# Layer 0's opening: the rows of ones by stack slot, constants' products on TensorE, the second batch's sums on GpSimd

**Trace summary.** How to read it: one execution, slowest core, us unless ns; L and a number is a source line. 1 busy time by engine, 2 the same in 40 slices (tenths; PEclk the granted TensorE clock), 3 DMA queues, 4 the chain that set the end, 5 groups by cost and what they waited for, 6 DMA issues and landing times.

```text
span 1396.4 us, 22515 instructions
## 1 busy us (share of the span) xinstructions
PE 1288.5 (92%) x6455; PEld 905.9 (65%) x6455; DVE 873.5 (63%) x2641; ACT 781.0 (56%) x1915; POOL 404.9 (29%) x515
## 2 busy tenths in 40 slices
PE   8989999888799998999999999999999978999993
PEld 7533443335467776678777777777777755677772
DVE  7668878845643365775676567766666755433555
ACT  5257776654423445766666666666666643266552
POOL 3132423101455544200010124001500151455553
PEclk8569999998899999999999999999999997999997
DMA  9361616215114542145000001000100019555763
GB/s 247 70 150 28 131 49 145 80 36 230 54 62 139 162 145 89 58 149 154 20 1 16 1 20 43 1 16 1 61 1 16 1 55 382 174 156 157 216 199 126
DMA packets 77719, 134.08 MB, mean 96 GB/s; under 512 B 12104, under 2 KB 51024, under 8 KB 76120
## 3 DMA queue, kind: packets, MB, share of 16 engines
q1 hardware_dynamic: 62448, 92.85, 21.9%
q0 software_dynamic: 13904, 37.89, 9.2%
q10 hardware_dynamic: 1248, 1.90, 0.4%
HBM read 77.03 MB, written 60.00 MB: 98 GB/s over the span
## 4 chain that ended last, share of the span: by engine, by line
PE 67%; DVE 13%; issue 6%; DMA 5%; ACT 5%; POOL 3%; SPq 0%; DVEq 0%; ACTq 0%; POOLq 0%
PE psum L127 8%; PE psum L2196 8%; PE psum L129 8%; PE psum L128 8%; PE psum L2857 6%; PE psum L2730 4%; PE psum L2903 4%; PE psum L2167 4%; PE psum L962 4%; PE psum L992 3%; PE psum L2764 2%; PE psum L886 2%; DVE psum L2131 2%; PE psum L2826 1%; DMA results<-r_fin,r_to 1%
## 5 line engine op out<-in xcount | busy, mean ns | idle before, releaser
L898 DVE TENSOR_REDUCE a_nmax<-psum 128x2 f32<-128x1024 f32 x128 | 155.7, 1218 | 56.1 <-PE psum L886 54.9
L2142 ACT ACTIVATE a_spare<-psum,a_nmax 128x128 f32<-128x128 f32 (+3 forms) x256 | 134.9, 527 | 94.8 <-DVE a_nmax L2131 84.9
L977 ACT ACTIVATE a_et<-psum 128x512 f32<-128x512 f32 x256 | 139.1, 595 | 74.8 <-PE psum L962 71.6
L2196 PE MATMUL psum<-a_et,a_v 128*128 128x512 f32 (+3 forms) x512 | 170.0, 434 | 1.7 <-DVE a_ctx L2213 1.5
L2926 POOL DMA_INDIRECT results<-r_fin,r_to x134 | 134.4, 1003 | 123.2 <-ACT r_fin L2918 58.7
L2131 DVE CUSTOM_DVE_ANT_0 psum<-psum,a_spare 128x128 f32<-128x128 f32 (+3 forms) x256 | 127.0, 496 | 61.8 <-PE psum L129 55.5
L2857 PE MATMUL psum<-m_w,m_xT 128*128 x536 | 150.4, 403 | 0.0
L2176 ACT ACTIVATE a_et<-psum 128x128 f32<-128x128 f32 (+3 forms) x256 | 111.3, 435 | 43.0 <-PE psum L2167 40.2
L127 PE MATMUL psum<-a_kT,a_q 128*128 128x128 f32 (+3 forms) x256 | 118.3, 462 | 1.4 <-ACT a_spare L2142 1.3
L962 PE MATMUL psum<-a_stk 52*128 52x512 f32 x256 | 108.4, 494 | 8.9 <-ACT a_et L977 7.8
L2167 PE MATMUL psum<-ident,a_spare 128*128 128x128 f32 x640 | 113.0, 274 | 1.9 <-DVE a_spare L2155 1.8
(11 more groups left out here) (346 smaller groups left out, 2950.0 us busy)
## 6 DMA issues: line engine op xcount, KB each, us to landing
r_xs<-slots SPq DMA_DIRECT2D x134, 129.0 KB, 2.4
slots<-empty SPq DMA_DIRECT2D x12, 1290.0 KB, 6.5
m_w<-in_experts SPq DMA_DIRECT2D x16, 768.0 KB, 14.3
stacks<-a_qk SPq DMA_DIRECT2D x32, 256.0 KB, 3.8
a_stk<-stacks POOLq DMA_DIRECT2D x28, 256.0 KB, 4.6
r_shared_hid<-results SPq DMA_DIRECT2D x12, 512.0 KB, 4.5
m_w<-in_experts SPq DMA_DIRECT2D x4, 1216.0 KB, 14.3
a_stk<-stacks POOLq DMA_DIRECT2D x35, 128.0 KB, 4.9
```

The lines of the kernel that those rows point to most:

```text
L898: dve.tensor_reduce(nmax[:, G % 2, qt, 2 * p:2 * p + 2], psum[:, n:n + 2, :], AX.X, ALU.max, negate=True).then_inc(s_max.sem, 1)
L977: act.activation(et[:, n % NET, 2 * p + hh, :], psum[:, 4 + hh, :], ACT.Exp).then_inc(s_e.sem, 1)
L2142: act.activation(e[:, u % NE, 0:W], psum[:, n, 0:W], ACT.Exp, bias=nmax[:, u % NE, :], scale=-1.0, accum_out=rsum[:, u % NE, :]).then_inc( ...
L2196: mm = pe.matmul(psum[:, n, kt * P:S], v[:, b % 2, kt, h // HPG1 * HD1:(h // HPG1 + 1) * HD1], queries(i, kt), start=(kt == 0), stop=(kt = ...
```

**Old kernel.**

| what | before |
|---|---|
| median of 3 runs | 1389.71 us |
| the profiled execution, its own time | 1397.82 us |
| its span | 1396.4 us |
| TensorE busy over the span | 92% |
| VectorE, ScalarE, GpSimd busy | 63%, 56%, 29% |
| chain that ended last, TensorE's share | 67% |
| first scores start | at 34.84 us |
| first turned scores start | at 62.80 us |
| mean of one maximum of VectorE (L898) | 1.218 us |
| products for scores (L886), first steps, each pair busy | 0.79 us |

**Task.**

```python
h = _layernorm(x, axis=-1) * (1 + ca) + sa          # sa, ca, ga from silu(c) @ wmod
q = proj(h, wq, bq); k = proj(h, wk, bk); v = proj(h, wv, bv)
q, k = rope(q, k)                                    # even columns turned, odd columns kept
scores = einsum('bhqd,bhkd->bhqk', q, k) / sqrt(hd)
ctx = einsum('bhqk,bhkd->bhqd', softmax(scores), v)
x = x + ga * (ctx @ wo.T + bo)
...                                                  # mixture of experts, then layer 1
```

**Change tried.** The rows of ones of `stk` were filled by two transfers for all three slots, early in the opening. Now they are filled slot by slot: slot 0 after the first stacks are asked for, slots 1 and 2 in steps 11 and 14; TensorE waits for a slot's ones at the slot's first turned scores. Products of constants (`tensor_fill`, fp32r, 512 columns, into a bank nobody reads) stand between the products of the modulation, in place of the four `tensor_warm` products ahead of the scores (which were 256 columns of fp32), and in steps 12 to 15. The rope sums of batch 1 go from VectorE in steps 16 and 18 to GpSimd in steps 9 and 10; the halves, the writes to DRAM and the stack's loads follow sooner, the loads on SyncE's queue and no longer on GpSimd's.

```diff
-def tensor_modulation(k, l, part, outs, w, bank, bank_free):
+def tensor_modulation(k, l, part, outs, w, bank, bank_free, between=None):
...
             mm = pe.matmul(ps[:, m, :], w[i][:, c:c + P], k.silu_c[:, l, i, :], start=(i == 0), stop=(i == KT - 1))
+        if between is not None and m % 2:
+            between()
...
-        s_ones = k.sem("dma_ones")
-        for row in (48, 112):
-            pool.dma_start(stk[row:row + 4, 1].rearrange("p a b c -> p (a b c)"),
-                           ins["ones"].bitcast(F32R)).then_inc(s_ones.sem, 16)
-            ones_in = s_ones.up(16)
+        s_ones, ones_in = k.sem("dma_ones"), {}
+
+        def gpsimd_ones(slot):
+
+            done = (s_ones, s_first, s_stk[2])[slot]
+            for row in (48, 112):
+                pool.dma_start(stk[row:row + 4, 1, slot].rearrange("p b c -> p (b c)"),
+                               ins["ones"].bitcast(F32R)).then_inc(done.sem, 16)
+                ones_in[slot] = done.up(16)
...
+        def tensor_fill(n, bank):
+
+            if bank == FILL_BANK and g.free.get(bank):
+                pe.wait_ge(*g.free[bank])
+            for _ in range(n):
+                mm = pe.matmul(psum[:, bank, :], ident_r[:, :], w_hi[:, 0:S], start=True, stop=True)
+            mm.then_inc(s_fill.sem, 1)
+            s_fill.up()
...
-            if u == 0:
-                pe.wait_ge(*ones_in)
+            if r == 0 and G < 2 * NH and G % 2 == 0:
+                pe.wait_ge(*ones_in[G // 2])
...
+        gpsimd_ones(0)
         for i in range(2):
             gpsimd_stack(1, i)
...
-        modulated = tensor_modulation(k, 0, 1, outs[1], wmod[1], MOD_BANK, g.free[MOD_BANK])
+        modulated = tensor_modulation(k, 0, 1, outs[1], wmod[1], MOD_BANK, g.free[MOD_BANK],
+                                      lambda: tensor_fill(1, FILL_BANK))
...
-        tensor_warm(4, WARM_BANK)
+        tensor_fill(8, FILL_BANK)
...
-        FIRST_V, FIRST_SUM, FIRST_HALVES, FIRST_MOD, GATES_AT = (8, 10), (16, 18), (17, 19), 14, 39
+        FIRST_V, FIRST_SUM, FIRST_HI, FIRST_LO, FIRST_TO, FIRST_STACK = (8, 10), (9, 10), (12, 14), (13, 17), (16, 19), (19, 22)
+        FIRST_MOD, GATES_AT, FILLS = 14, 39, {12: 4, 13: 1, 14: 1, 15: 1}
...
+            if s in FILLS:
+                pe.wait_ge(*late.free[7])
+                tensor_fill(FILLS[s], 7)
...
-            if s in FIRST_SUM:
-                vector_rope_odd(1, FIRST_SUM.index(s))
-                vector_rope_sum(1, FIRST_SUM.index(s))
...
-            if s in FIRST_HALVES:
-                scalar_halves(1, FIRST_HALVES.index(s))
+            if s in FIRST_HI:
+                scalar_halves(1, FIRST_HI.index(s))
...
-            if s in FIRST_HALVES:
-                gpsimd_halves(1, FIRST_HALVES.index(s))
-            if s - 4 in FIRST_HALVES:
-                gpsimd_stack(2, FIRST_HALVES.index(s - 4))
+            if s in FIRST_SUM:
+                gpsimd_rope_sum(1, FIRST_SUM.index(s))
+            if s in FIRST_LO:
+                gpsimd_halves(1, FIRST_LO.index(s))
+            if s in (11, 14):
+                gpsimd_ones(1 + (11, 14).index(s))
...
-            if s - 1 in FIRST_HALVES:
-                sync_to(1, FIRST_HALVES.index(s - 1))
+            if s in FIRST_TO:
+                sync_to(1, FIRST_TO.index(s))
+            if s in FIRST_STACK:
+                ready = load_stack(sp, s_keys, 2, FIRST_STACK.index(s))
+                stk_in[2, 0] = stk_in[2, 1] = ready,
```

More of the change, by code:

```diff
@@ L651, in vector_bias @@
             s_ot.up()
+        s_fill = k.sem("pe_fill")
+        def tensor_fill(n, bank):
[5 more added lines that the diff above has]
+            s_fill.up()
         s_warm = k.sem("pe_fill")
@@ L1096, in tensor_last_out @@
                 o_done[b, m] = s_o.up()
[L1098 to L1105, removed]
         def tensor_last_back(half):
@@ L1185, in attention0 @@
         late.free = g.free
-        WARM_BANK, ROWS_BANKS, MOD_BANK = 7, (4, 5), 6
+        WARM_BANK, ROWS_BANKS, MOD_BANK, FILL_BANK = 7, (4, 5), 6, 2
         tensor_warm(5, WARM_BANK)
@@ L3288, in pair_ones @@
 def pair_ones():
-    ones = np.zeros((2, 2, 3, HALF0 // 2, 2, S), np.float32)
+    ones = np.zeros((2, 2, HALF0 // 2, 2, S), np.float32)
     for n in range(2):
-        ones[n, :, :, :, n] = 1.0
+        ones[n, :, :, n] = 1.0
     return ones.reshape(4, -1)
```

**After the run.** The kernel now needs 0.89% less time.

The changed kernel takes 1380.49 us, the median of 9 runs (1375.92 to 1386.31); the kernel before takes 1391.6 us in its 9 runs (1387.08 to 1401.28). The ratio is 0.9911, with a 95% interval of 0.9882 to 0.994: 11.1 us faster, going by the medians.

What follows compares the result with a forecast made beforehand. The prediction took TensorE, slowed by its clock, to bound the first thirteen steps. It summed 2 us (queue), 2 us (ones) and, weighted, 8 to 12 us (clock), and gave 1376 us, with a range from 1365 to 1391 us.

Steps and rivals of the forecast that it cites:

- TensorE bounds the first steps at 1.2 GHz: First thirteen steps: TensorE at clock 0.50 takes 2.30 us a step, VectorE's maximum 1.22 us, so TensorE is the bound.
- The clock's term: Opening: at the upper clock level a step falls from 2.30 to about 1.3 us; weighted, 8 to 12 us gained.
- the products of constants hold the clock, for 8 to 12 us: Opening: constants fill stretches where TensorE waits; if they hold the upper level, 8 to 12 us are gained, weighted.
- even odds: The chance, about even, given to the clock, as 28 us of unbroken work did not raise it before.
- 12 to 16 us: Unweighted clock gain: some 12 us over thirteen steps, and up to 4 more in the following ones.
- VectorE's four passes count nothing: Four passes leave VectorE, which isn't the bound in the opening at the low clock; nothing was counted.
- GpSimd's queue 2 us: Third half's loads leave GpSimd's queue, where they stood ahead of the column of maxima; 2 us counted.
- the early ones slow the DMA: Start: while two transfers of ones are in flight, DMA falls from about 400 to 50 to 100 GB/s for 8 us.
- the first scores start 1 to 4 us sooner: Opening: if the ones cause part of the DMA slowdown, first scores start 1 to 4 us sooner; 2 us counted.
- a shift of the opening reaches the end nearly whole: Stages behind the opening run at TensorE's pace, so a shift of the opening reaches the end nearly whole.

**Why the prediction came out where it did.**

The forecast was 1376 us (1365 to 1391) and faster with a chance of 0.72; measured were 1380.49 us and a ratio of 0.9911. Direction and range held. The reasons held only in part, so that the size came out so near is partly luck. The change has three parts: rows of ones filled slot by slot and later (the later ones), products of constants on TensorE, and the second batch's rope sums on GpSimd with its stack loads on SyncE's queue (the moved sums and loads).

**The main cause.** The kernel is 11.1 us faster because TensorE's clock stays at its upper level through nearly all of the first 100 us (0.96 on average from 28 to 110 us, against 0.60 in the profile of before). That profile took 6 us longer than the median of its kernel, but the timed executions say the same: the clock over the whole span is 0.967 in the median with the change and 0.956 without, and among 69 executions of the kernel before 0.01 of it goes with about 10 us. The part of the change that the gain can't do without is the move of the second batch's rope sums from VectorE to GpSimd and of its stack loads from GpSimd's queue to SyncE's. With that part alone put back, and all else of the change kept, the ratio to the kernel before is 1.0002 (0.9962 to 1.0042). With it there, either of the two other parts is enough for a gain: 0.9925 with the later ones and no constants, most of it; 0.995 with the constants and early ones, over half. That part alone gives 0.9982 (0.9946 to 1.0019), the later ones alone 0.9998 and the constants alone 0.9994.

**That TensorE bounds the first steps at 1.2 GHz: true of the profile, too general for the kernel.** The forecast read steps of 2.30 us at a clock of 0.50 from one execution, and took a wait ahead of the first scores for what brought the clock down. In that profile it was 0.50 until 32 us, 1.00 from 33 to 36 us, the wait included, and 0.50 again from 37 us. In the kernel with the moved sums and loads alone, the code up to step 8 is the same as before, and its first steps ran at 1.00. The profiled execution of before took 1397.82 us where the median is 1391.6 us. The clock's term was sized from the worse part of a spread that the kernel has from run to run: 30 of 31 executions of the kernel before lie between 1386.26 us, at a mean clock of 0.96, and 1406.88 us, at 0.944. Nor does such a wait always bring the fall: with the later ones and the constants, but the sums and loads as before, TensorE waited 1.66 us for the first stacks and the clock stayed at 1.00.

**That the products of constants hold the clock, for 8 to 12 us: this step failed, in what it named as the cause.** The constants alone gave 0.9994 (0.995 to 1.0037). Leaving all of them out of the changed kernel still gave 0.9925 (0.9888 to 0.9962). The size of 8 to 12 us is near the 10 or 11 that the clock gave, but it belongs to the whole change and not to the constants; and by the forecast's own even odds its 12 to 16 us would weigh 6 to 8. In the profiles constants do go with a held clock where they stand: of the kernels whose clock was up before it, the three without those of steps 12 to 15 had 0.58, 0.62 and 0.67 in the stretch from 52 to 60 us, the six that have them 0.89 to 1.00. Their cost was held to lie mostly in waits; with them the first scores start 1.27 us and the first turned scores 2.33 us later than without. But where VectorE and GpSimd make TensorE wait ten steps later, as with the constants alone, the clock falls there (0.54 from 68 to 98 us) and the lead is gone.

**That VectorE's four passes count nothing, and GpSimd's queue 2 us: this step failed too, and it is the larger miss.** The argument was that VectorE isn't the bound at the low clock. But once the clock is up a step takes 1.32 us, of which VectorE's maximum takes 1.22; then the four passes, 3.5 us, are on the chain when they are put back, and behind them the clock falls. Their price is paid in the state that the change was to bring about, and they were priced in the old one. Together with the loads they make the difference between 1.0002 and 0.9911, 12 to 13 us of 1391.6. The way there is shown for a part only: in the profile with them put back the opening is 3.8 us behind, and another 4.7 us are lost at the fifteenth group, in a later fall of the clock that may be chance.

**That the early ones slow the DMA, and the first scores start 1 to 4 us sooner without: right by themselves, and worth nothing by themselves.** Every kernel with early ones has a stretch of some 8 us at 50 to 110 GB/s from about 15 us on, and no kernel with late ones has it. GpSimd's first load of a stack goes out at 25.90 us instead of 27.60. With the later ones alone the first scores start at 32.79 us instead of 34.84, the 2 us of the forecast, but the time is that of before (0.9998). In the whole change they start at 34.39 us, only 0.45 us sooner, as the eight constants run until then. The page "SBUF — State Buffer" of the Trainium skill, section "Door 1: The DMA port swizzle", says that the bandwidth of a transfer depends on how many of the memory's ports its partitions reach, and has 27.6 GB/s for a transfer of 1 MiB to partitions 0 to 3. The ones go to two sets of four partitions; an estimate by that page, if both are written at once, is 2 x 27.6 = 55 GB/s. About half of the slow slices of before show 50 to 64 GB/s, but that doesn't bear the estimate out: from 15.4 to 23.5 us the queue of the ones moved 0.10 of the 0.72 MB, some 12 GB/s, and the rest was other transfers. No run here isolates the port.

**That a shift of the opening reaches the end nearly whole: right.** The lead was 22.5 us at the sixteenth group of layer 0 and 19.4 us at the end of the span, between the two profiled executions.

**What stays open.** Each kernel was profiled once, so what its clock did in a given stretch is one execution's; the ratios rest on 9 or 10. Why the clock comes back after some 10 us in one kernel (later ones with moved sums, no constants) and after over 40 us in another (moved sums and loads alone), with TensorE busy for most of the time in both, isn't shown. Nor is how much of the 0.9911 is due to the constants: with them 0.9911, without them 0.9925, and the intervals overlap almost wholly. With the sums and loads put back the mean clock over the span is 0.9615 in the median, above the 0.956 of before; by the relation above some 5 us of the gain should be left, and none was measured, with an interval of 0.4% to either side. The four passes of VectorE and the loads in GpSimd's queue were put back together, so their shares aren't told apart either.

**What to carry to other kernels.**

Price every operation that a change moves in the state that the change is to bring about: an engine that has slack while TensorE runs at 1.2 GHz can be the bound once TensorE runs at 2.4 GHz, and the clock may fall behind the wait that it makes (here 3.5 us of VectorE's passes). Removing one of two waits in a row may give nothing at all, as the clock that is kept at the first can be lost at the second (0.9998 with the later ones alone); so undo each part from the whole, and don't only add each to the start. And before a stretch at a low clock is counted as a gain, compare the profiled execution's own time with the median: one that lies 6 us above it can hold low stretches that other runs don't have.

**What the runs showed of the hardware that was not expected.**

The lower level of the clock can last although TensorE has no idle time: in the profile of before it was 0.50 from 40 to 60 us with TensorE busy for 20.00 of 20 us, and with the moved sums and loads alone it was 0.50 from 60 to 92 us with 30.13 of 32 us busy. The upper level can last with more idle time than that: with the full change it was 1.00 in the following stretches, where TensorE is busy for 6.9 of 8 us.

```profile
60.00:68.00 8.00, 6.91 (x45) 2.50 (x44) 6.48 (x6) 6.20 (x12) 0.00 (x0) 1.00 0.45 125
68.00:76.00 8.00, 6.86 (x44) 2.70 (x40) 6.12 (x8) 5.14 (x10) 1.01 (x3) 1.00 0.91 210
```

So the stretch at the lower level can be far longer than the wait ahead of it: a wait of 1.83 us for GpSimd was followed by some 17 us at the lower level (with the later ones alone, the means of 0.62, 0.50 and 0.82 in three stretches of 8 us from 76 to 100 us). A wait of much the same length, 1.66 us for the first stacks in the kernel with the later ones and the constants, was followed by none. And the same code doesn't always get the same level: the first steps ran at about 0.5 in the profile of before and at 1.00 with the moved sums and loads alone, which has the same instructions up to there. The page "TensorE: Matmul & The Clock Gate" of the Trainium skill, section "What's actually happening", says that the point at which the clock rises differs from run to run of one kernel; the two traces agree in kind, with a difference that lasts for the whole stretch from 37 to 52 us. That sustained activity releases the lower level, as the same section has it, isn't what the 20 us from 40 to 60 us of the profile of before show, and there the measurement decides.
